# Last head pair's attention: steps of the first norm and of the boundary row's norm placed more slots behind their loads

### What is the reference?

```python
q, k, v = (x @ W + b, split into 16 heads)      # for Wq, Wk, Wv
q, k = rope(q), rope(k)
scores = jnp.einsum('bhqd,bhkd->bhqk', q, k) / sqrt(64)
ctx = jnp.einsum('bhqk,bhkd->bhqd', softmax(scores), v)
x = layernorm(x + ctx)                           # the first norm
x_prev = jnp.concatenate([zeros, x[:, :-1, :]], axis=1)
xr = mu_r * x + (1 - mu_r) * x_prev
xk = mu_k * x + (1 - mu_k) * x_prev
r = sigmoid(xr @ W_r.T)
k_act = square(relu(xk @ W_k.T))
x = layernorm(x + r * (k_act @ W_v.T))
```

### What was edited?

All distances are in slots. `LDLAT` is the least distance from the end of `T1` to the first transpose of a unit, `UNIT` that between the two units of a tile. The steps of a unit move from its load: statistics of its two blocks from 9 and 15 to 14 and 21, root from 18 to 24, scaling from 20 to 25, the store from 21 to 27. For the boundary row, the root moves from 20 to 24 behind its product and the scaling from 23 to 26; its statistics stay at 17.

```diff
-LDLAT = 26
-UNIT = 12
+LDLAT = 29
+UNIT = 13
...
-    UNIT_ST = 21
+    UNIT_ST = 27
...
     for g, u in unit_at.items():
-        assert done["fT", 4 * u] > g + 20
+        assert done["fT", 4 * u] > g + 25
...
-            row_at = done["bV", 4 * HP - 1] + 20
+            row_at = done["bV", 4 * HP - 1] + 24
...
-                if g - 18 in unit_at:
-                    unit_root(unit_at[g - 18])
+                if g - 24 in unit_at:
+                    unit_root(unit_at[g - 24])
...
-                if g == row_at + 6:
+                if g == row_at + 9:
                     row_norm()
-                if g - 9 in unit_at:
-                    unit_stats(unit_at[g - 9], 0)
-                if g - 15 in unit_at:
-                    unit_stats(unit_at[g - 15], 1)
-                if g - 20 in unit_at:
-                    unit_norm(unit_at[g - 20])
+                if g - 14 in unit_at:
+                    unit_stats(unit_at[g - 14], 0)
+                if g - 21 in unit_at:
+                    unit_stats(unit_at[g - 21], 1)
+                if g - 25 in unit_at:
+                    unit_norm(unit_at[g - 25])
```

### Where does the old version spend its time?

One profiled execution on the slowest core, in us unless ns is written; L12 is line 12 of the kernel. 1 busy time (PEld: TensorE's weight loads), 2 busy tenths in 40 slices (PEclk: granted clock), 3 DMA queues, 4 the chain that ended last, 5 costly groups with the idle time before them and its releaser, 6 DMA issues. The chain is left out here.

```text
span 2550.8 us, 74315 instructions; the slowest of 8 cores (2527.5 to 2550.8 us)
## 1 busy us (share of the span) xinstructions
PE 2319.1 (91%) x28696; PEld 1085.5 (43%) x28696; DVE 1031.8 (40%) x2231; ACT 2301.9 (90%) x2301; POOL 244.0 (10%) x255
## 2 busy tenths in 40 slices
PE   3779998999999999999999999999999887888787
PEld 2434444444444444444444444444444433333332
DVE  3544333443253334443343434433443214533644
ACT  3459999999999999999999999999999999994564
POOL 1111110100010001000010001000100002212000
PEclk9989999999999999999999999999999999997778
DMA  9976771223213231233122222331132053305001
GB/s 272 317 168 153 171 187 60 89 89 116 72 68 106 95 98 50 96 119 100 48 88 101 93 64 84 109 109 47 68 109 89 18 93 105 104 6 202 33 34 67
DMA packets 69060, 261.30 MB, mean 102 GB/s; under 512 B 7668, under 2 KB 24180, under 8 KB 49910
## 3 DMA queue, kind: packets, MB, share of 16 engines
q1 hardware_dynamic: 64838, 227.19, 26.0%
q0 software_dynamic: 3888, 29.36, 6.8%
HBM read 248.13 MB, written 37.75 MB: 112 GB/s over the span
## 5 line engine op out<-in xcount | busy, mean ns | idle before, releaser
L845 ACT ACTIVATE pt<-ps_s,mhat 128x1024 bf16<-128x1024 f32 x2048 | 2110.7, 1114 | 35.4 <-PE ps_s L754 27.8
L754 PE MATMUL ps_s<-a,kT 64*64 64x512 bf16 x8192 | 839.4, 396 | 97.2 <-ACT pt L845 92.2
L773 PE MATMUL ps_x<-pt,v_sb 64*64 64x512 bf16 x4096 | 619.8, 377 | 3.3 <-issue 3.3
L773 PE MATMUL ps_y<-pt,v_sb 64*64 64x512 bf16 x4096 | 613.9, 377 | 1.1 <-issue 1.1
L754 PEld LDWEIGHTS ps_s<-a,kT 64*64 64x64 bf16 x8192 | 263.5, 103 | 723.5 <-issue 686.7
L544 PE MATMUL ps_g<-xt,a 128*128 128x512 bf16 x1024 | 272.1, 392 | 58.6 <-ACT xt L825 47.5
L877 POOL TENSOR_TENSOR a<-kT 128x512 bf16<-128x512 bf16 x128 | 132.8, 1038 | 1550.6 <-DVE kT L950 1550.6
L556 PE MATMUL ps_g<-a,xt 128*128 128x128 bf16 x4096 | 272.8, 221 | 7.7 <-DVE a L965 5.9
L773 PEld LDWEIGHTS ps_x<-pt,v_sb 64*64 64x64 bf16 x4096 | 232.4, 106 | 94.6 <-issue 4.6
L623 PE MATMUL ps_g<-pt,ones_sb 128*32 128x512 bf16 x4096 | 269.9, 384 | 0.6 <-ACT pt L845 0.6
L556 PEld LDWEIGHTS ps_g<-a,xt 128*128 128x128 bf16 x4096 | 232.2, 98 | 67.7 <-issue 66.5
(11 more groups left out here) (169 smaller groups left out, 1344.1 us busy)
## 6 DMA issues: line engine op xcount, KB each, us to landing
xt<-xT_spill SPq DMA_DIRECT2D x96, 1024.0 KB, 5.2
pt<-xT SPq DMA_DIRECT2D x16, 2048.0 KB, 15.7
a<-cs SPq DMA_DIRECT2D x128, 256.0 KB, 2.7
xt<-xT POOLq DMA_DIRECT2D x16, 1024.0 KB, 13.2
xT_spill<-xt SPq DMA_DIRECT2D x16, 1024.0 KB, 9.0
ctx_spill<-a SPq DMA_DIRECT2D x32, 256.0 KB, 2.5
a<-x_own SPq DMA_DIRECT2D x16, 512.0 KB, 5.4
a<-wqkv POOLq DMA_DIRECT2D x8, 768.0 KB, 10.7
```

The lines of the kernel that those rows point to most:

```text
L754: r = pe.matmul(ps_s[n % 2][half * 64:half * 64 + 64, h * 512:(h + 1) * 512], kT[p % 2][h * 64:h * 64 + 64, c * 128 + half * 64:c * 128 + ...
L773: r = pe.matmul(acc[h * 64:h * 64 + 64, :], v_sb[p % 2][half * 64:half * 64 + 64, c * 128 + h * 64:c * 128 + h * 64 + 64], pt[half * 64:ha ...
L845: act.activation(pt[:, ppos(g) * 1024:(ppos(g) + 1) * 1024], ps_s[g % 2][:, :], AF.Exp, bias=mhat[:, g // WIN:g // WIN + 1], scale=0.125). ...
```

### How fast was the old version?

| what | value |
|---|---|
| time, median of 3 runs | 2551.78 us |
| profiled execution: its own time; span of the slowest core (core 1) | 2552.43 us; 2550.8 us |
| spans of the 8 cores | 2527.5 to 2550.8 us |
| busy over the span, core 1: ScalarE; TensorE; VectorE; GpSimd | 2301.9 (90%); 2319.1 (91%); 1031.8 (40%); 244.0 us (10%) |
| one exp of a slot (L845, x2048), mean | 1114 ns |
| the same in 2000 to 2040 us, ScalarE's share there | 39.02 of 40.00 us |
| the two scalings of a unit (L1139), at 2135.87 us | 1.53 us |
| granted TensorE clock in 2120 to 2140, 2140 to 2160, 2160 to 2180 us | 0.96, 0.95, 1.00 |
| last exp ends; first matmul of the feed-forward (L1380) | 2302.64; 2310.62 us |

### What did the forecast say?

ScalarE's exp was taken to set the pace of every slot in the last pair; 4.0 us gained, less 1.6 us in the tail and 0.8 us at transposes, gave 1.6 us less: 2550.2 us, range 2546.8 to 2554.2 us.

### Faster or slower?

The edit cost 0.62% of the run time.

The changed kernel takes 2565.18 us (median of 5 runs, 2563.41 to 2572.48) against 2551.78 us before; the ratio is 1.0062 with a 95% interval of 1.0047 to 1.0077. It is slower by about 0.6%; its fastest execution lies above the slowest of the three before. Timed again beside the experiments it took 2560.6 us (median of 8, 2554.08 to 2591.81) against 2550.9 us (median of 20, 2543.42 to 2557.66), ratio 1.0063 (1.0024 to 1.0102).

The account below looks back on a forecast made before the run.

Parts of the forecast that it names:

- The step that failed: First tile's chain from transposes over mix and hidden products: starting up to 4 slots later costs only pieces behind attention, 1.6 us.
- strongest way to a slower end: Tail takes three pieces and their evictions, about 4 us, tight transposes 1.5 us for each of two units: 2554.8 us.
- The gain: ScalarE's idle time in the last pair: 1.2 + 0.5 us at roots, 1.29 + 0.99 us of score waits, 4.0 us.
- The waits at the two roots: ScalarE's waits at the first unit's root, 1.2 us, and the boundary row's, 0.5 us, both gone with later roots.
- VectorE's wait for the adds: VectorE's 22.9 us waiting for GpSimd's adds before the units' statistics, all taken away by statistics 5 and 6 slots later.
- waits for scores: Two of ScalarE's waits from late evictions, 1.29 and 0.99 us, right behind VectorE's waits for adds, counted as gained.
- The tail: Behind attention's last slot, ahead of the last row sum: one hidden product or one and a half uncovered, taken as 1.6 us.
- The transposes waiting for the scaling: Distance from scaling to first transpose shrinks to 1 slot; TensorE may wait in two units, 0.4 us each at ScalarE, 0.8 us.

### Why was the prediction wrong?

The prediction was 2550.2 us, 0.06% faster: 4.0 us of ScalarE's idle time regained, 1.6 us lost in the tail, 0.8 us lost at transposes that would wait for the scaling. Measured were 2565.18 us, 0.62% slower (0.47 to 0.77%), outside the range of 2546.8 to 2554.2 us. Timed a second time the changed kernel took 2560.6 us against 2550.9 us, again slower than the whole range.

**The main cause of the loss** is the order of GpSimd's work: two adds that wait for loads came to stand ahead of two operations that another chain needed. The longer distances put the first tile's transposes up to 6 slots later, and with them the mix. The last two of the eight differences that GpSimd makes for it fell from slots 1931 and 1934 to 1937 and 1940, behind the two adds of the second tile's first unit, which stayed at slot 1936. These adds wait for loads that are issued just ahead of them. On the slowest core GpSimd sat 9.10 and 3.64 us at them, the mix on VectorE waited 13.76 us, the first hidden product on TensorE 10.55 us, and ScalarE, which sets the pace, 11.65 us; on the eight cores ScalarE's wait was 10.7 to 13.5 us. With these two adds alone put behind the mix again, and the rest of the change kept, the kernel took 2546.5 us against 2560.6 us for the changed one and 2550.9 us for the one before on the same chip (medians), and no wait of ScalarE on the four cores read was over 1.3 us. The old kernel with these adds alone put ahead of the end of the mix got the same wait, of 13.1 to 17.4 us.

**The step that failed** is the one that says what the later slots cost. The prediction followed the chain from the transposes over the mix and the hidden products, and said that starting it up to four slots later costs only the pieces that fall behind the last slot, 1.6 us; a wait in the middle of the pair stood at nothing, and its strongest way to a slower end, 2554.8 us, had none either. It took the delay as a shift of everything behind it, but the second tile's first unit hangs on its own context and stays at slot 1933. Two chains that share engines moved against each other, and on GpSimd, 10% busy, two instructions of one changed places with two of the other. What the runs showed in place of the nothing is one wait of 10.7 to 13.5 us at ScalarE. GpSimd's adds were looked at only for how late they come to VectorE, its differences for the mix not at all, though the kernel's plan gives the slots of both. The shift was also larger than taken, six slots and not four, but four would have been enough: the last difference would have come to slot 1938, behind the adds at 1936.

**The gain** of 4.0 us came near. With the adds put behind the mix, the last pair took 5.4 us less than before on the same four cores (229.6 against 235.0 us; 4.4 us less than the mean of all eight cores before). The waits at the two roots, 1.2 and 0.5 us, went as forecast. VectorE's wait for the adds, forecast to go wholly, fell on the slowest core from 22.9 to 2.9 us and stayed at 3.9 to 5.7 us on five others. More than half of the sum, though, was put down to a reason that the rows do not bear out: 1.29 and 0.99 us of waits for scores were read as late evictions right behind such waits of VectorE. Ahead of the first, the row sum on TensorE at 2139.18 us took 1.90 us instead of 1.05 us, at a granted clock of 0.52 (2139.1 to 2142.0 us), after TensorE had been busy for only 0.40 of the 2.60 us from 2134.0 us, around ScalarE's wait at the root. The second was a late eviction, but VectorE had not waited for the add ahead of it; its pair of scalings took 3.44 us instead of 1.53 us while that add ran on GpSimd:

```profile
2203.76 2.35 POOL L900 TENSOR_TENSOR a<-a 128x1024 f32<-128x1024 f32 x1 [3.85 <-DMA a<-x_own]
...
2203.95 3.44 DVE L1139 TENSOR_SCALAR a<-a,lnm 128x1024 f32<-128x1024 f32 x2
```

So that the sum came near is in part luck.

**The tail** was about right too: from the last exp to the first matmul of the feed-forward 11.1 us against 9.2 us, 1.9 us more against 1.6 us forecast. Three pieces of hidden products of 1.04 us stand behind the last scores instead of one, so two more, which is the one hidden product that was forecast.

**The transposes waiting for the scaling**, forecast at 0.8 us, cost nothing: in the changed kernel, and in the one with the adds behind the mix, which keep this distance of one slot, no wait of TensorE for a scaling shows on any of the eight cores.

**The sum of the stretch**: pair and tail took 253.6 us against 243.2 us, 10.4 us more. Some 4.4 to 5.4 us gained, 1.9 us lost in the tail and about 12 us lost at the wait give 8.5 to 9.5 us. The times rose by 13.4 us in the first timing and by 9.7 us in the second, so the stretch covers the second. What the first has above it, some 3 us, is outside the part that was changed: in the profiled execution the same instructions from the first exp to the start of the stretch took 5.4 us longer on the mean of the cores than in that of before. On cores 4 to 7 this part, which is the same in all the kernels run, took between 1910.6 and 1917.9 us in their profiled executions, the changed kernel at the long end both times; whether any of it belongs to the change stays open.

### What carries over to other kernels?

When a step of a fixed schedule is moved, list for every engine, also the least busy one, which instructions change places, not only how far each moves; the plan of the kernel shows it before anything runs. An instruction that waits for a load must not stand ahead of work of another chain that is ready: here an engine with 10% of the span busy cost the bottleneck about 12 us in that way. A distance that is bound to one event (here the second tile's context) and one bound to another (the first tile's) need a check against each other like those that the kernel already has for other pairs.

### What did the hardware show that was not expected?

On the slowest core of the changed kernel, VectorE's mix step, which reads two tiles from SBUF, takes 0.74 us by itself. The one that started at 2215.97 us took 2.92 us, while GpSimd's add, also from SBUF, ran from 2216.00 for 2.34 us; another, at 2213.16 us beside a difference on GpSimd, took 1.44 us. So the long wait was stretched by an estimated 2.9 us more, (2.92 - 0.74) + (1.44 - 0.74), while GpSimd and the mix ran at the same time. The Trainium skill says on the page "SBUF — State Buffer", in its summary of rules, that when VectorE has two SBUF inputs while a GpSimd operation reads SBUF, the second to issue "fully blocks" until the first finishes. The trace agrees in size: 0.74 + 2.34 = 3.08 us against 2.92 us measured. The add kept its 2.34 us, so it was VectorE's step that was held, although its record starts 0.03 us ahead of the add's; so close together, the starts do not tell which of the two issued first. In the kernel before, the pair of scalings that started 0.19 us behind an add was the one held, 3.44 us instead of 1.53 us.

The pause also cost clock. On the same core the granted clock was 1.00 in the 10 us ahead of 2210 us, 0.63 in the 9.7 us in which TensorE did nothing, 0.54 in the 3.3 us behind them, near the lower of its two levels (1.2 of 2.4 GHz), and 1.00 again from 2223 us. The first hidden piece therefore took 1.86 us instead of 1.04 us, 0.8 us on the path of the scores.
